# Middle attention stage: one product per slot, the query products in the shared bank, eight heads of halves, a new order on Pool, and normalising on ScalarE

### What is the reference?

```python
xn = layer_norm(x, g1, b1)               # x: the context, 375 tokens
ln_lat = layer_norm(latents, g2, b2)     # latents: layernorm of the 112 tokens
q = ln_lat @ Wq
kv = jnp.concatenate([xn, ln_lat], axis=1) @ Wkv
k, v = jnp.split(kv, 2, axis=-1)
q, k, v = (to_heads(q), to_heads(k), to_heads(v))
weight = jnp.einsum('bhld,bhnd->bhln', q * scale, k * scale)
weight = jnp.where(full_mask[:, None, None, :], weight, neg)
weight = jax.nn.softmax(weight.astype(jnp.float32), axis=-1).astype(q.dtype)
out = jnp.einsum('bhln,bhnd->bhld', weight, v)
out = out.transpose(0, 2, 1, 3).reshape(b, l, heads * dim_head)
return out @ Wout                        # then x = x + tanh(g_xattn[1]) * out
```

### What does the change do?

The projections get a list, `ITEMS`: keys 0 to 3, query half 0, key 4, query half 1, keys 5 to 7, then the values. Keys and values take the two banks in turn, one in each slot; the two query products go to the lent bank `ps_x` in slots 3 and 4. A product waits for the reader of the one before the last in its own bank, so the first product of a batch no longer waits for the last item of the batch before. `halves` and `pT` hold eight heads (`TURN`) in place of four. On Pool the splitting and storing of expert weights, `aim_rows`, `send_rows` and `deviation` stand in other slots, and two small operations make a shift, minus mean times reciprocal deviation. Normalising the coming tokens (`normalise`), and scaling and shifting them out of `ps_x` (`nitem`), move from VectorE to ScalarE as activations with a scale and a bias for each partition. `b2_f` and `b2_s` become parts of `xr`.

```diff
         sums = [sb(f"sums{i}", [T, H], F32) for i in range(2)]
-        halves = sb("halves", [T, RING, 2, NB1 * KB1], F16)
-        pT = sb("pT", [128, RING, 2, NB1, 128], F16)
+        TURN = 8
+        halves = sb("halves", [T, TURN, 2, NB1 * KB1], F16)
+        pT = sb("pT", [128, TURN, 2, NB1, 128], F16)
...
-        P_K, P_Q, P_V, PI = 0, IT, IT + 2, IT + 2 + 2 * NB1
+        ITEMS = [("k", 0), ("k", 1), ("k", 2), ("k", 3), ("q", 0), ("k", 4), ("q", 1), ("k", 5), ("k", 6), ("k", 7)]
+        ITEMS += [("v", n) for n in range(2 * NB1)]
+        P_V, PI = ITEMS.index(("v", 0)), len(ITEMS)
+
+        def before_bank(k):
+
+            n = [i for i in range(k) if ITEMS[i][0] != "q"]
+            return n[-2] + 1 if len(n) > 1 else len(n) - 1
...
         PSLOT, k = {}, 0
-        for s, n in enumerate([2, 2] + [1] * 14):
-            PSLOT[s] = list(range(k, k + n))
-            k += n
+        for s in range(H):
+            PSLOT[s] = [k]
+            k += 2 if ITEMS[k + 1:k + 2] and ITEMS[k + 1][0] == "q" else 1
         assert k == PI
 
-        XSLOT = {1: ("h", 0), 2: ("r", 0), 6: ("h", 1), 8: ("n", 0), 9: ("h", 2), 10: ("n", 1), 11: ("n", 2), 13: ("h", 3), 14: ("h", 4)}
+        XSLOT = {1: ("h", 0), 2: ("r", 0), 3: ("q", 0), 4: ("q", 1), 6: ("h", 1), 8: ("n", 0), 9: ("h", 2), 10: ("n", 1), 11: ("n", 2),
+                 13: ("h", 3), 14: ("h", 4)}
 
         def lent_before(s):
 
             n = [XSLOT[t][0] for t in XSLOT if t < s]
-            return n.count("h"), n.count("n"), n.count("r")
+            return n.count("h"), n.count("n"), n.count("r"), ([0] + [ITEMS.index(XSLOT[t]) + 1 for t in XSLOT if t < s and XSLOT[t][0] == "q"])[-1]
+
+        def product_bank(k):
+
+            return ps_x if ITEMS[k][0] == "q" else ps_p[sum(kind != "q" for kind, _ in ITEMS[:k]) % 2]
...
-                need_all(sp, settled, (s_lo[h % 2], H // 2, b, h // 2 + 1), (s_pv, H, b, h - RING + 1))
-                sp.dma_start(pT[:, h % RING, :, :, 0:T].rearrange("p s j n -> p (s j) n"),
-                             halves[:, h % RING, :, :].rearrange("p s n -> p (s n)"), transpose=True).then_inc(s_turned[h % RING], 16)
+                need_all(sp, settled, (s_lo[h % 2], H // 2, b, h // 2 + 1), (s_pv, H, b, h - TURN + 1),
+                         (s_turned[h % RING], 16 * (H // RING), b, 16 * (h // RING)))
+                sp.dma_start(pT[:, h % TURN, :, :, 0:T].rearrange("p s j n -> p (s j) n"),
+                             halves[:, h % TURN, :, :].rearrange("p s n -> p (s n)"), transpose=True).then_inc(s_turned[h % RING], 16)
...
                 pool.tensor_tensor(rstd[:, :], var[:, :], neg_half[:, :], ALU.pow).then_inc(s_rstd, 1)
+                pool.tensor_scalar(away[:, :], mv[:, :, 0], -1.0, None, ALU.mult).then_inc(s_rstd, 1)
+                need(pool, s_rstd, 3, c, 2)
+                pool.tensor_tensor(shift[:, :], away[:, :], rstd[:, :], ALU.mult).then_inc(s_rstd, 1)
...
+                        if s == 5:
+                            aim_rows(b - 2)
                         if s == 6:
-                            aim_rows(b - 2)
-                        if s == 8:
                             send_rows(b - 2)
-                    if s in (0, 4):
-                        split_chunk(b, par, s // 4)
-                    if s in (2, 5):
-                        store_chunk(b, par, s // 4, pair)
                     if s == 1 and ahead(b, 1):
                         mask_bias(b + 1, 1 - par)
-                    if s == 5 and ahead(b, 2):
+                    if s == 2:
+                        split_chunk(b, par, 0)
+                    if s == 4:
+                        store_chunk(b, par, 0, pair)
+                    if s == 4 and ahead(b, 2):
                         deviation(b + 2)
+                    if s == 8:
+                        split_chunk(b, par, 1)
                     if s in (10, 12, 14) and ahead(b, 2):
+                    if s == 12:
+                        store_chunk(b, par, 1, pair)
...
             def item(c, par, k):
-                ps = ps_p[k % 2]
-
-                need(pe, s_ifree, PI, c, max(k - 1, 0))
+                ps = product_bank(k)
+                kind, n = ITEMS[k]
+
+                if kind != "q":
+                    need(pe, s_ifree, PI, c, before_bank(k))
                 if k == 0:
                     need(pe, s_tsplit, 6, c, 6)
                 tok = tok_s[par]
-                if k < P_Q:
-                    last = product(ps[:, 0:NK], lambda a, t: wkv_s[:, a, t, k * 128:(k + 1) * 128],
+                if kind == "k":
+                    last = product(ps[:, 0:NK], lambda a, t: wkv_s[:, a, t, n * 128:(n + 1) * 128],
                                    lambda a, t: tok[:, a, t, 0:NK])
-                elif k < P_V:
-                    for n in range(4):
-                        j = 4 * (k - P_Q) + n
-                        last = product(ps[:, n * T:(n + 1) * T], lambda a, t: wq_s[:, a, t, j * 128:(j + 1) * 128],
+                elif kind == "q":
+                    for i in range(4):
+                        j = 4 * n + i
+                        last = product(ps[:, i * T:(i + 1) * T], lambda a, t: wq_s[:, a, t, j * 128:(j + 1) * 128],
                                        lambda a, t: tok[:, a, t, C:NK])
                 else:
-                    j, half = (k - P_V) // 2, (k - P_V) % 2
-                    n = rows_of(j)
-                    last = product(ps[0:n, :], lambda a, t: tok[:, a, t, j * KB1:j * KB1 + n],
+                    j, half = n // 2, n % 2
+                    keys = slice(j * KB1, j * KB1 + rows_of(j))
+                    last = product(ps[0:rows_of(j), :], lambda a, t: tok[:, a, t, keys],
                                    lambda a, t: wkv_s[:, a, t, INNER + half * 512:INNER + (half + 1) * 512])
                 last.then_inc(s_item, 1)
...
-            def lend(b, s):
+            def lend(b, par, s):
 
                 kind, k = XSLOT[s]
-                if kind == "h" and first(b) or kind == "n" and not ahead(b, 2) or kind == "r" and early(b, 2):
+                if (kind == "h" and first(b) or kind == "n" and not ahead(b, 2) or kind == "r" and early(b, 2)
+                        or kind == "q" and not ahead(b, 1)):
                     return
-                nh, nn, nr = lent_before(s)
+                nh, nn, nr, nq = lent_before(s)
                 if not first(b):
                     need(pe, s_hfree, HI_, b - 1, nh)
                 if ahead(b, 2):
                     need(pe, s_nfree, NI, b + 2, nn)
                 if not early(b, 2):
                     need(pe, s_rank, 1, b - 2, nr)
-                if kind == "h":
+                if nq and ahead(b, 1):
+                    need(pe, s_ifree, PI, b + 1, nq)
+                if kind == "q":
+                    item(b + 1, 1 - par, ITEMS.index((kind, k)))
+                elif kind == "h":
                     if k < H_O:
                         need(pe, s_oread, 2, b - 1, k + 1)
                     hitem(b - 1, k)
...
-                ps = ps_p[k % 2]
+                ps = product_bank(k)
+                kind, n = ITEMS[k]
                 need(act, s_item, PI, c, k + 1)
...
+            def normalise(c):
+                need(act, s_rstd, 3, c, 3)
+                need(act, s_nitem, NI, c, 0)
+                for j in range(NB0):
+                    last = act.activation(ctx_n[:, j, :], ctx_t[:, j, :], ACT.Identity, bias=shift[0:KB0, j:j + 1], scale=rstd[0:KB0, j:j + 1])
+                last.then_inc(s_norm, 1)
+                act.activation(x2_n[:, :], x2_t[:, :], ACT.Identity, bias=shift[0:T, NB0:NB0 + 1], scale=rstd[0:T, NB0:NB0 + 1]).then_inc(s_norm, 1)
+
+            def nitem(c, k):
+                need(act, s_nitem, NI, c, k + 1)
+                if k == 0:
+                    need(act, s_tsplit, 6, c, 0)
+                if k < N_L:
+                    act.activation(tok_f[:, k, 0:C], ps_x[:, 0:C], ACT.Identity, bias=affine[:, 1, k:k + 1], scale=affine[:, 0, k:k + 1]).then_inc(s_nfree, 1)
+                else:
+                    for t in range(KT):
+                        last = act.activation(tok_f[:, t, C:NK], ps_x[:, t * T:(t + 1) * T], ACT.Identity, bias=affine[:, 3, t:t + 1], scale=affine[:, 2, t:t + 1])
+                    last.then_inc(s_nfree, 1)
+
             def high_half(b, h):
                 need(act, s_exp, H, b, h + 1)
-                need(act, s_turned[h % RING], 16 * (H // RING), b, 16 * (h // RING))
-                act.activation(halves[:, h % RING, HI, 0:NK], prob[:, h % RING, 0:NK], ACT.Copy).then_inc(s_hi, 1)
+                need(act, s_turned[h % RING], 16 * (H // RING), b, 16 * ((h - TURN) // RING + 1))
+                act.activation(halves[:, h % TURN, HI, 0:NK], prob[:, h % RING, 0:NK], ACT.Copy).then_inc(s_hi, 1)
...
                     kind, k = XSLOT.get(s - 1, ("", 0))
+                    if kind == "q" and ahead(b, 1):
+                        item(b + 1, 1 - par, ITEMS.index((kind, k)))
```

(97 more changed lines are left out.)

### What did one profiled run look like?

One profiled execution on the slowest core, in us unless ns is written; L12 is line 12 of the kernel. 1 busy time (PEld: TensorE's weight loads), 2 busy tenths in 40 slices (PEclk: granted clock), 3 DMA queues, 4 the chain that ended last, 5 costly groups with the idle time before them and its releaser, 6 DMA issues. The chain is left out here.

```text
span 1492.5 us, 43700 instructions
## 1 busy us (share of the span) xinstructions
PE 1278.8 (86%) x13508; PEld 918.0 (62%) x13508; DVE 1126.8 (75%) x3238; ACT 953.7 (64%) x2456; POOL 822.4 (55%) x1172
## 2 busy tenths in 40 slices
PE   5999999999973989897897979989799976288995
PEld 3788888888751346554564546545555555188994
DVE  4899999999973488786886868868778773378772
ACT  3888888878871377675775657666667663155663
POOL 3644454444453465675775666656757764145664
PEclk8999999999995999998998989989999996589997
DMA  5333333333301276776766776757767685663323
GB/s 167 102 114 96 123 95 117 114 103 117 95 11 38 75 124 141 139 145 114 130 147 123 137 138 118 152 118 140 136 121 149 127 174 96 223 217 53 59 38 75
DMA packets 303993, 175.39 MB, mean 118 GB/s; under 512 B 250234, under 2 KB 291586, under 8 KB 300720
## 3 DMA queue, kind: packets, MB, share of 16 engines
q1 hardware_dynamic: 287632, 130.94, 40.9%
q0 software_dynamic: 13168, 35.80, 9.4%
q10 hardware_dynamic: 3024, 6.47, 1.5%
HBM read 64.48 MB, written 41.96 MB: 71 GB/s over the span
## 5 line engine op out<-in xcount | busy, mean ns | idle before, releaser
L1451 PE MATMUL b_ps_p<-b_tok_s,w_s 128*128 128x112 f16 (+1 forms) x1536 | 238.6, 308 | 46.5 <-DVE b_v_s L1733 42.8
L1277 POOL TENSOR_TENSOR b_halves<-b_prob,b_halves 112x487 f16<-112x487 f32 x128 | 147.9, 1156 | 140.5 <-ACT b_halves L1636 140.3
L1630 ACT ACTIVATE b_prob<-b_prob,b_top 112x487 f32<-112x487 f32 x256 | 178.1, 696 | 50.9 <-DVE b_top L1738 48.5
L1451 PEld LDWEIGHTS b_ps_p<-b_tok_s,w_s 128*128 128x128 f16 x1536 | 112.0, 101 | 156.6 <-issue 82.6
L1738 DVE CUSTOM_DVE_ANT_0 b_prob<-b_ps_s,b_keep 112x487 f32<-112x487 f32 x256 | 167.4, 655 | 40.7 <-POOL b_keep L1260 23.4
L1451 PE MATMUL b_ps_p<-w_s,b_tok_s 128*128 128x512 f16 (+1 forms) x768 | 187.7, 380 | 0.0
L1636 ACT ACTIVATE b_halves<-b_prob 112x487 f16<-112x487 f32 x256 | 155.3, 607 | 32.6 <-DMA b_pT<-b_halves 32.0
L701 ACT ACTIVATE a_prob<-a_prob,a_top 112x375 f32<-112x375 f32 x256 | 156.4, 611 | 4.5 <-DVE a_top L837 3.4
L837 DVE CUSTOM_DVE_ANT_0 a_prob<-a_ps_s,a_keep 112x375 f32<-112x375 f32 x256 | 138.5, 541 | 24.3 <-PE a_ps_s L593 21.7
L1552 PEld LDWEIGHTS b_ps_o<-b_v_s,b_pT 128*128 128x128 f16 (+1 forms) x3072 | 124.5, 100 | 40.8 <-DMA b_pT<-b_halves 18.1
L1552 PE MATMUL b_ps_o<-b_v_s,b_pT 128*128 128x64 f16 (+1 forms) x3072 | 135.2, 195 | 13.2 <-DMA b_pT<-b_halves 13.1
(11 more groups left out here) (258 smaller groups left out, 3001.0 us busy)
## 6 DMA issues: line engine op xcount, KB each, us to landing
xs<-a_blank SPq DMA_DIRECT2D x14, 1032.0 KB, 4.0
c_w_pool<-w_split SPq DMA_DIRECT2D x8, 1600.0 KB, 11.0
b_wch_f<-in_w_experts POOLq DMA_DIRECT2D x32, 384.0 KB, 4.5
w_split<-b_wch_s POOLq DMA_DIRECT2D x32, 384.0 KB, 4.3
a_ctx_f<-in_ctxT SPq DMA_DIRECT2D x16, 375.0 KB, 3.6
a_k_stack<-a_k_s SPq DMA_DIRECT2D x64, 93.8 KB, 2.8
b_ctx_t<-in_ctx SPq DMA_DIRECT2D x16, 375.0 KB
c_xt<-xs SPq DMA_DIRECT2D x35, 129.0 KB, 2.7
```

The costliest lines, as they stand in the source:

```text
L1277: pool.tensor_tensor(halves[:, h % RING, LO, 0:NK], prob[:, h % RING, 0:NK], halves[:, h % RING, HI, 0:NK], ALU.subtract).then_inc(s_lo[1], 1)
L1451: last = pe.matmul(out, sta(a, k), mov(m, k), start=(k == 0 and n == 0), stop=(k == tiles - 1 and n == 2))
L1630: act.activation(prob[:, h % RING, 0:NK], prob[:, h % RING, 0:NK], ACT.Exp, bias=top[:, h % RING:h % RING + 1], scale=-1.0, accum_out=sums ...
```

### What were the times without the change?

| | |
|---|---|
| time, median of 3 runs | 1486.99 us (1485.8 to 1488.27) |
| the profiled execution's own time | 1494.09 us |
| its span | 1492.5 us |
| TensorE (PE) busy | 1278.8 us, 86% |
| VectorE (DVE) busy | 1126.8 us, 75% |
| ScalarE (ACT) busy | 953.7 us, 64% |
| GpSimd (POOL) busy | 822.4 us, 55% |

### What did the forecast say?

TensorE was taken to bound the middle stage; 13 (plain edges) + 18 (loop edges) + 12 (clock) - 6 (query product) - 2 (ScalarE) = 35 us gained, so 1452 us, range 1436 to 1474.

### What happened to the run time?

Run time went down by 3.0%.

| | before | after |
|---|---|---|
| time, median | 1487.61 us (1485.8 to 1488.27, 4 runs) | 1443.95 us (1439.59 to 1445.23, 4 runs) |
| ratio of the times | | 0.9703, 95% interval 0.9681 to 0.9726 |
| span of the profiled execution | 1492.5 us | 1441.8 us |
| busy PE / DVE / ACT / POOL | see above | 1264.8 / 1092.9 / 1003.9 / 827.7 us |

What follows compares the result with a forecast made beforehand.

Steps and rivals of the forecast that it cites:

- that step: Before a batch's first key product: TensorE's wait for VectorE's read of the last value product, 34.2 us over 11 waits, is avoided.
- The plain edges: Between batches without a loop edge: a 1.32 us product and 0.52 us values run inside the wait; 1.8 us each, 13 us.
- small waits: In the middle stage: Pool's earlier half of a head and eight heads of buffers take away small waits; no size given.
- The loop edges: At some 7 loop edges: TensorE's idle time falls from 5.10 to 2.5 us, 2.6 us gained each, 18 us.
- residue of 2.5 us: At a loop edge: TensorE still waits 2.5 us of 5.10 for VectorE's first maxima and the read behind it.
- 5.66 us of idle time: At a loop edge before the change: VectorE starts its first maxima 5.66 us late.
- The clock: Behind loop edges: twelve matmuls at the lower clock cost 2.4 us an edge; mostly regained, about 12 us.
- The deductions: Taken off the gain: 6 us for the second query product's wait and 2 us for ScalarE's fuller slots.
- second query product: In the lent bank: it waits for the bank it shares with the first, about 0.4 us a batch, 6 us lost.

### Why was the prediction right?

**The main cause.** The new schedule of products is the gain. The kernel before with this schedule alone took 1441.4 us (ratio 0.9683, 0.9655 to 0.9711), the whole change 1443.95 us (0.9703, 0.9681 to 0.9726), and the change with the old schedule put back 1479 us (0.9936), against some 1487 us before. The first product of a batch no longer waits for VectorE's read of the last value product; that wait was 34.9 us from 600 to 1100 us and is 0.5 us after. The forecast put the gain there, and that step holds. The schedule is three things in one (one product in each slot, the older reader, the query products in the lent bank), and they were not tried apart.

**The plain edges.** The forecast was 1.8 us each at some 7 edges, 13 us, as a product of 1.32 us and the values of 0.52 us fit in the 2.12 us of waiting. Each batch has one small product for the ranks, and the distance from one to the next can be read in the trace. The six such intervals inside the loop without a loop edge fell from 44.6 to 42.8 us in the mean, 1.8 us; without the first, which ran partly at the lower clock before, it is 1.4 us. That the size agrees is partly luck. The whole 2.12 us went, and with it two small waits, 5.7 us from 600 to 1100 us for the tokens' read out of the lent bank and 3.6 us for transposed halves. In their place came 12.4 us of waiting before the ranks' product, which sits in the lent bank too, and 4.1 us for the reads of keys. The forecast had small waits going but gave them no size, and it did not have the new ones. Its count was off as well: 10 of the 15 steps from batch to batch are plain, four of them outside the loop. Two of these lie ahead of the first ranks' product, where 7.7 us went, and the last two gave 1.1 us together.

**The loop edges.** The forecast had some 7, with 2.5 us of 5.10 left to wait and part of the 2.4 us of lower clock given back, 4.3 us each and 30 us in all. There are five, and each fell from 51.4 to 46.1 us, 5.3 us and 26.5 us in all: too many edges and too small a gain for each all but cancelled. The residue of 2.5 us was right for the schedule alone: there TensorE idles 2.10 + 0.35 us. In the whole change it is gone, since VectorE is ready when the scores are. The forecast took its 5.66 us of idle time as given. The part of it behind the scores was the loading of its instructions at the loop's branch: 19 packets in an instruction queue between 700 and 1080 us before, none after, 21 again with 26 tiny writes in the loop, or with 58 ahead of it.

**The clock.** The forecast had about 12 us of lower clock given back. Over the eleven intervals of the loop, five with a loop edge and six without, TensorE's busy time for the same work fell by 7.6 us, at a granted clock of 0.98 in place of 0.95. Behind a loop edge twelve matmuls took 4.7 to 5.1 us before, against 2.64 at full clock: almost all at the lower of the two levels. After the change the first six take 1.41 us, the full clock, at one of the five edges, and 2.00 to 2.62 us at the other four; the next six are at the full clock at all five. The two longest edges have a reason more each: in the one of 47.9 us TensorE was held 4.67 us at the branch, and in the one of 47.6 us a key and a query product behind the ranks' product ran at the lower clock (2.50 and 1.96 us against 1.41 and 1.36). The others are 44.2 to 45.4 us.

**The deductions.** The forecast took off 6 us for the second query product, which shares the lent bank with the first, and 2 us for ScalarE. The first term was mis-sized: from 600 to 1100 us the profile shows no wait of TensorE for the query products, and ahead of that two, 2.1 us. The lent bank did cost something, but at the ranks' product. That these 8 us are also the distance from the forecast (1452 us) to the result (1443.95 us) proves nothing, as the counts of edges and the clock were off too.

**The other parts.** Normalising on ScalarE, Pool's new order and eight heads of halves were forecast to take away small waits. Together they add nothing that can be measured on top of the schedule (the two intervals above overlap). The wait for transposed halves, which eight heads were to shorten, is gone from 600 to 1100 us with the schedule alone and four heads as well. The move alone is worth 12 us (0.9925), because it spares VectorE's loop the loading. With the loading brought back into the changed kernel it took 1451.6 us, about 8 us more. So part of that gain is the schedule's too: an edge fell by 4.6 us with the schedule alone, by 2.7 us with the move alone and by 5.3 us with all. The other part is lost between the edges, where a plain interval is 42.8 us with all and 42.0 us with the schedule alone; there the ranks' product waits up to 1.65 us in place of 0.92. Whether the move, Pool's new order or the eight heads costs those 0.8 us was not tried apart, and neither was the schedule with the move and nothing else.

**What the move does do.** With Pool's new order and VectorE normalising in slot 6 the kernel took 1495 us, 51 us more than the whole change: three operations took 4.62 us while Pool was at work, against 1.05 us for the same three in slot 7 beside Pool's old order, 1602 ns against 406 ns an operation in the mean. The Trainium skill, "SBUF — State Buffer", section "Terms", says that VectorE and GpSimd arbitrate for a shared pair of ports, held for a whole instruction while the loser blocks. The trace agrees, in that the three end within 0.2 us of Pool's run of four operations. On ScalarE the three take 1.57 us in the same place. Which of the two, the slot or Pool's order, makes the meeting was not tried apart.

### What carries over to other kernels?

When the last reader of one round holds the first product of the next, move the products so that the first one needs only an older reader: 2 us of work put ahead of the wait gave 3% here. Before adding gains, ask of each part which wait it shortens: two parts that shorten the same one are worth less than the sum, here no more than the larger. And take part of a change back only together with where it stood in time, since the same operation, one slot earlier and beside another order of Pool's, took four times as long.

### What did the runs show of the hardware?

- TensorE itself is held 2.1 to 2.7 us at four of the five loop edges before and after the change, and 5.03 and 4.67 us at the fifth.
- VectorE's float32 operations with a scalar for each partition, from SBUF to SBUF, took 406 ns beside little of Pool's work and 1602 ns in the mean beside much of it.
